# Three of four token tiles scaled on ScalarE in the second half of the states, the gate product in place, and another order of the feed-forward pieces

**Profiler page.** How to read it: one execution, slowest core, us unless ns; L and a number is a source line. 1 busy time by engine, 2 the same in 40 slices (tenths; PEclk the granted TensorE clock), 3 DMA queues, 4 the chain that set the end, 5 groups by cost and what they waited for, 6 DMA issues and landing times. The chain is left out here.

```text
span 4500.7 us, 52081 instructions
## 1 busy us (share of the span) xinstructions
PE 4104.4 (91%) x16640; PEld 2265.5 (50%) x16640; DVE 3866.1 (86%) x4705; ACT 3254.9 (72%) x5314; POOL 3484.2 (77%) x2314
## 2 busy tenths in 40 slices
PE   5889999999999999999999999999999999999976
PEld 2454555554555555555555555555555555555543
DVE  1888888898889898889888898898888998888883
ACT  3677777777777777777777777777777777777763
POOL 1878888788788788887788787887788787787782
PEclk9899999999999999999999999999999999999978
DMA  1444544544444544444544444544444544444442
GB/s 56 97 103 112 113 108 97 117 113 111 112 109 97 117 112 111 112 105 101 117 111 111 112 105 102 117 111 110 113 102 103 117 113 110 113 103 101 110 109 54
DMA packets 183890, 477.79 MB, mean 106 GB/s; under 512 B 18561, under 2 KB 18817, under 8 KB 183234
## 3 DMA queue, kind: packets, MB, share of 16 engines
q0 software_dynamic: 73728, 268.47, 31.6%
q1 hardware_dynamic: 109890, 205.99, 14.4%
HBM read 171.35 MB, written 34.60 MB: 46 GB/s over the span
## 5 line engine op out<-in xcount | busy, mean ns | idle before, releaser
L419 POOL TENSOR_TENSOR dbx<-u,b_all 128x2048 f32<-128x2048 f32 x512 | 2433.8, 4754 | 0.1
L461 ACT ACTIVATE dec<-dt,neg_a 128x512 f32<-128x512 f32 x2048 | 1411.1, 691 | 938.4 <-DVE h L590 932.4
L590 DVE TENSOR_TENSOR_SCAN h<-dec,state,dbx 128x512 f32<-128x512 f32 x1536 | 1912.8, 1272 | 113.4 <-ACT dec L461 109.1
L698 PEld LDWEIGHTS h_tok<-eye,h 128*128 128x128 f32 x8192 | 999.0, 142 | 1419.6 <-issue 715.2
L698 PE MATMUL h_tok<-eye,h 128*128 128x128 f32 x8192 | 1268.9, 279 | 310.5 <-ACT weighed L534 306.8
L746 PE MATMUL ring<-mixed,w_k 128*128 128x512 f32 x2048 | 983.7, 599 | 17.6 <-DVE mixed L645 17.6
L746 PE MATMUL ring<-w_v,key 128*128 128x512 f32 x2048 | 986.9, 593 | 0.0
L746 PE MATMUL ring<-w_r,mixed 128*128 128x512 f32 x2048 | 977.3, 593 | 0.0
L608 DVE SCALAR_TENSOR_TENSOR xs<-h_tok,bc_tok,xs 128x512 f32<-128x512 f32 x1024 | 757.6, 740 | 214.4 <-PE h_tok L698 210.3
L427 POOL DMA_DIRECT2D xs<-weighed x512 | 479.9, 937 | 376.5 <-ACT weighed L534 230.6
L534 ACT ACTIVATE weighed<-h_tok,bc_tok 128x512 f32<-128x512 f32 x1024 | 690.0, 674 | 4.4 <-PE h_tok L698 3.6
(11 more groups left out here) (46 smaller groups left out, 2057.9 us busy)
## 6 DMA issues: line engine op xcount, KB each, us to landing
xs<-weighed POOLq DMA_DIRECT2D x512, 512.0 KB, 4.8
b_all<-scratch_b SPq DMA_DIRECT2D x512, 256.0 KB, 3.3
xs<-in_x SPq DMA_DIRECT2D x32, 1024.0 KB, 7.6
out_y<-xs SPq DMA_DIRECT2D x32, 1024.0 KB, 8.2
w_k<-in_wk_t SPq DMA_DIRECT2D x1, 1024.0 KB
w_r<-in_wr_t SPq DMA_DIRECT2D x1, 1024.0 KB
w_v<-in_wv_t SPq DMA_DIRECT2D x1, 1024.0 KB
scratch_b<-bc_t SPq DMA_DIRECT2D x64, 16.0 KB
```

Of the source, the lines that this page charges most:

```text
L419: pool.tensor_tensor(dbx[:, (N * j + n) % DBX_DEEP], u[:], b_n, ALU.mult).then_inc(dbx_ready, 1)
L461: act.activation(dec[:, unit % 2], dt[:, j % 2, g], ACT.Exp, scale=neg_a[:, g, n:n + 1]).then_inc(dec_ready, 1)
L590: dve.tensor_tensor_scan(h[:, (N * j + n) % H_DEEP, g], dec[:, unit % 2], dbx[:, (N * j + n) % DBX_DEEP, g], 0.0 if j % PER_BATCH == 0 els ...
L698: ins = pe.transpose(h_tok[:, q % 2, g * P:(g + 1) * P], h[:, (N * j + m) % H_DEEP, g, t * P:(t + 1) * P], eye[:])
```

**Timings so far.**

- time, median of 3: 4500.9 us
- profiled execution, its own time: 4502.55 us
- its span: 4500.7 us
- TensorE busy: 4104.4 us, 91%
- VectorE busy: 3866.1 us, 86%
- GpSimd busy: 3484.2 us, 77%
- ScalarE busy: 3254.9 us, 72%
- mean granted TensorE clock: 0.982 of full speed

**Task.**

```
def ffn(x):                       # called with layernorm(x), result times 0.5
    x_prev = x shifted by one token
    xr = mu_r*x + (1-mu_r)*x_prev;  xk = mu_k*x + (1-mu_k)*x_prev
    r = sigmoid(xr @ W_r.T);  k = xk @ W_k.T
    return r * (square(relu(k)) @ W_v.T)

def scan(x):
    dt_r, B, C = split(x @ x_proj_w.T + b)          # 64, 16, 16 wide
    dt = softplus(dt_r @ dt_proj_w.T + dt_b)
    h[t, d, n] = exp(-dt*exp(A_log)) * h[t-1, d, n] + dt*x*B[t, n]
    return sum over n of h[t, d, n] * C[t, n]

x = x + 0.5*ffn(ln(x));  x = x + scan(ln(x));  x = x + 0.5*ffn(ln(x))
```

**Change tried.** In states 8 to 15 VectorE takes only tile 0 and ScalarE takes tiles 1, 2 and 3, which are then one transfer of three tiles. ScalarE's weighing comes in the phase of the turn itself instead of one later, and its buffers are two of three tiles instead of three of two. The product with the gate is written over the gate's own tile (`gated` goes away), and the wait on the residual addition moves from VectorE to ScalarE. The pieces have another order and other costs in the timetable; a phase can hold three entries of a table instead of two, and the norms two instead of three.

```diff
-W_DEEP = 3
+W_DEEP = 2
-WEIGH_LATER = 7
+WEIGH_LATER = 6
-STORE_AT = 5
+STORE_AT = 6
-ON_VECTOR = 2
-WEIGHED = 2
...
-ORDER = (some("K1", 0, 0, 1, 2, 3) + some("R1", 0, 0, 1, 2, 3)
-         + some("V1", 0, 0) + some("T2", 2, 0) + some("V1", 0, 1) + some("T2", 2, 1) + some("V1", 0, 2)
-         + some("T2", 2, 2, 3) + some("V1", 0, 3)
-         + some("K2", 2, 0, 1, 2, 3)
-         + some("R2", 2, 0) + some("Z", 0, 0, 1, 2, 3) + some("R2", 2, 1) + some("P", 0, 0) + some("R2", 2, 2)
-         + some("C", 0, 0) + some("D", 0, 0, 1, 2, 3) + some("R2", 2, 3)
-         + some("T1", -1, 0) + some("V2", 2, 0) + some("T1", -1, 1) + some("V2", 2, 1)
-         + some("T1", -1, 2) + some("V2", 2, 2) + some("T1", -1, 3) + some("V2", 2, 3))
-PE_COST = {"T": 0.8, "Z": 0.5, "C": 0.3}
+ORDER = (some("K1", 0, 0, 1, 2, 3)
+         + some("R1", 0, 0, 1, 2)
+         + some("V1", 0, 0)
+         + some("R1", 0, 3)
+         + some("T2", 2, 0, 1, 2)
+         + some("V1", 0, 1, 2)
+         + some("T2", 2, 3)
+         + some("V1", 0, 3)
+         + some("K2", 2, 0, 1, 2, 3)
+         + some("R2", 2, 0)
+         + some("Z", 0, 0, 1, 2, 3)
+         + some("R2", 2, 1)
+         + some("P", 0, 0)
+         + some("R2", 2, 2)
+         + some("C", 0, 0)
+         + some("D", 0, 0, 1, 2, 3)
+         + some("V2", 2, 0)
+         + some("R2", 2, 3)
+         + some("T1", -1, 0)
+         + some("V2", 2, 1)
+         + some("T1", -1, 1, 2, 3)
+         + some("V2", 2, 2, 3))
+PE_COST = {"T": 0.5, "Z": 0.7, "C": 0.3, "V": 0.7, "D": 0.8}
-SOFTPLUS_LATER = 2
+SOFTPLUS_LATER = 1
-TILES = (0, 2, 1, 3)
+SPLIT = 8
+def tiles_on_vector(m):
+    return 2 if m < SPLIT else 1
+def tile_of(unit):
+    m, q = divmod(unit, TT)
+    return (0, 2, 1, 3)[q] if m < SPLIT else q
+def on_vector(unit):
+    return tile_of(unit) < tiles_on_vector(unit // TT)
+SUMS, WEIGHED = (sum(on_vector(u) == own for u in range(4 * N)) for own in (True, False))
+def read_of(unit):
+    return sum(on_vector(u) == on_vector(unit) for u in range(unit + 1))
...
-    def place(table, at, *what, most=2):
+    def place(table, at, *what, most=3):
...
-            at = place(act, at, "N" + kind, 0, s, most=3)
+            at = place(act, at, "N" + kind, 0, s, most=2)
...
-        gated = sb("gated", [P, 2, D])
-        weighed = sb("weighed", [P, W_DEEP, 2, D])
+        weighed = sb("weighed", [P, W_DEEP, TT - 1, D])
...
-                pool.tensor_tensor(xs[:, j % RING, t], xs[:, j % RING, t], gated[:, t % 2], ALU.add).then_inc(
+                pool.tensor_tensor(xs[:, j % RING, t], xs[:, j % RING, t], gate[:, t], ALU.add).then_inc(
...
             def accumulate(j, m):
-                k = N * j + m
-                pool.wait_ge(weighed_done, WEIGHED * (k + 1))
+                k, first = N * j + m, tiles_on_vector(m)
+                pool.wait_ge(weighed_done, WEIGHED * j + read_of(TT * m + TT - 1))
+                if m == SPLIT and m > 0:
+                    pool.wait_ge(summed, SUMS * j + read_of(TT * m - 2))
                 if k > 0:
                     pool.wait_ge(landed, 16 * k)
-                pool.dma_start(xs[:, j % RING, 2:4], weighed[:, k % W_DEEP], accum_op=ALU.add).then_inc(landed, 16)
+                pool.dma_start(xs[:, j % RING, first:TT], weighed[:, k % W_DEEP, first - 1:TT - 1],
+                               accum_op=ALU.add).then_inc(landed, 16)
...
                 elif what == "R":
+                    if (at := after(TT * (ffn_number(KIND[piece[1]], j) - 1) + k + 1)) is not None:
+                        act.wait_ge(x_added, at)
                     act.activation(gate[:, k], src, ACT.Tanh, scale=0.5).then_inc(free, 1)
...
-                    if (phase - WEIGH_LATER) % 2 == 1:
+                    if not on_vector((phase - WEIGH_LATER) % PHASES):
...
-                if (at := after(TT * ffn_number(KIND[which], j) + k - 1)) is not None:
-                    dve.wait_ge(x_added, at)
-                dve.scalar_tensor_tensor(out=gated[:, k % 2], in0=gate[:, k], scalar=1.0, in1=ring[:, b],
+                dve.scalar_tensor_tensor(out=gate[:, k], in0=gate[:, k], scalar=1.0, in1=ring[:, b],
...
-                    if (phase - SUM_LATER) % 2 == 0:
+                    if on_vector((phase - SUM_LATER) % PHASES):
...
             def turn_h(it, j, unit):
-                if (at := after(2 * k + q // 2)) is not None:
-                    pe.wait_ge(weighed_done if q % 2 else summed, at)
+                before, old = (j, unit - 2) if unit >= 2 else (j - 1, unit - 2 + PHASES)
+                if before >= 0 and on_vector(old):
+                    pe.wait_ge(summed, SUMS * before + read_of(old))
+                if before >= 0 and not on_vector(old):
+                    pe.wait_ge(weighed_done, WEIGHED * before + read_of(old))
```

More of the change, by code:

```diff
@@ L490, in read_bank @@
                     if what == "C":
-                        if (at := after(ON_VECTOR * N * (j - 1))) is not None:
+                        if (at := after(SUMS * (j - 1))) is not None:
                             act.wait_ge(summed, at)
@@ L524, in weigh @@
             def weigh(it, j, unit):
-                m, q = divmod(unit, TT)
-                k, t = N * j + m, TILES[q]
-                if unit == 1:
+                m, t = unit // TT, tile_of(unit)
+                k = N * j + m
+                if read_of(unit) == 1:
                     act.wait_ge(*read_through(it, j, "C", 0))
@@ L533, in weigh @@
                     act.wait_ge(landed, 16 * (k - W_DEEP + 1))
-                act.activation(weighed[:, k % W_DEEP, t - ON_VECTOR], h_tok[:, q % 2], ACT.Copy,
+                act.activation(weighed[:, k % W_DEEP, t - 1], h_tok[:, unit % 2], ACT.Copy,
                                scale=bc_tok[:, j % 2, t, N + m:N + m + 1]).then_inc(weighed_done, 1)
@@ L595, in sum_column @@
             def sum_column(it, j, unit):
-                m, q = divmod(unit, TT)
-                t, number = TILES[q], ON_VECTOR * (N * j + m) + q // 2
+                m, t = unit // TT, tile_of(unit)
                 if unit == 0:
@@ L606, in sum_column @@
                 if m > 0:
-                    dve.wait_ge(summed, number - ON_VECTOR + 1)
+                    dve.wait_ge(summed, SUMS * j + read_of(TT * (m - 1) + 2 * t))
                 dve.scalar_tensor_tensor(
-                    out=xs[:, j % RING, t], in0=h_tok[:, q % 2], scalar=bc_tok[:, j % 2, t, N + m:N + m + 1],
+                    out=xs[:, j % RING, t], in0=h_tok[:, unit % 2], scalar=bc_tok[:, j % 2, t, N + m:N + m + 1],
                     in1=xs[:, j % RING, t], op0=ALU.mult, op1=ALU.add).then_inc(summed, 1)
@@ L616, in statistics @@
                 if step == 0 and kind == 1:
-                    dve.wait_ge(summed, ON_VECTOR * N * (j + 1))
-                if step == ON_VECTOR and kind == 1:
+                    dve.wait_ge(summed, SUMS * (j + 1))
+                if step == tiles_on_vector(N - 1) and kind == 1:
                     dve.wait_ge(landed, 16 * N * (j + 1))
@@ L688, in turn_h @@
             def turn_h(it, j, unit):
[L690 to L693, removed]
-                if (at := after(2 * k + q // 2)) is not None:
-                    pe.wait_ge(weighed_done if q % 2 else summed, at)
+                m, t = unit // TT, tile_of(unit)
+                if t == 0:
+                    pe.wait_ge(scanned, DG * (N * j + m + 1))
+                before, old = (j, unit - 2) if unit >= 2 else (j - 1, unit - 2 + PHASES)
[3 more added lines that the diff above has]
+                    pe.wait_ge(weighed_done, WEIGHED * before + read_of(old))
                 for g in range(DG):
-                    ins = pe.transpose(h_tok[:, q % 2, g * P:(g + 1) * P],
+                    ins = pe.transpose(h_tok[:, unit % 2, g * P:(g + 1) * P],
                                        h[:, (N * j + m) % H_DEEP, g, t * P:(t + 1) * P], eye[:])
```

**Forecast.** The prediction took TensorE to set the pace, closely followed by VectorE, in one ring of fixed orders. About a quarter of TensorE's 306.8 us wait, 75 us, would come back, giving 4426 us, range 4335 to 4500 us.

**After the run.** The kernel now needs 2.7% less time.

The kernel after takes 4380.6 us, the median of 4 runs (4377.71 to 4383.01), against 4501.1 us of the kernel before on the same chip (4 runs): a ratio of 0.9732, 95% interval 0.9716 to 0.9749. That is 120.5 us less; forecast were 4426 us, in a range of 4335 to 4500 us.

What follows compares the result with a forecast made beforehand.

Steps and rivals of the forecast that it cites:

- VectorE's load reaches TensorE through ScalarE's decays: ScalarE's decays wait 932.4 us for VectorE's scans, delaying weighings TensorE needs; 5.9 us a chunk less on VectorE helps.
- GpSimd's issue: Issuing transfers on GpSimd in half of the states: predicted to grow 2.5 us per chunk, covered by idle time.
- The early weighing frees the PSUM buffer sooner: ScalarE's weighing one phase earlier, right behind the turn, was to free TensorE's PSUM buffer sooner; no separate size given.
- The gate product in place: Product written over the gate's tile: predicted to take away nothing that shows among the large waits.
- a quarter of TensorE's wait for the weighing: Of TensorE's 306.8 us wait before the turns, 2.3 us a chunk or 75 us in all would come back.
- The strongest way to the other side: In states 8 to 15 added ScalarE weighings delay TensorE's turns: 87 us added, 4588 us; chance of slower 0.11.

**Why the prediction was right in its number and wrong in its cause.**

- **The main cause of the gain.** The kernel after is 120.5 us faster (4380.6 against 4501.1 us) because the feed-forward pieces stand in other phases of the timetable and the weighing comes in the phase of the turn. These two parts alone, put into the kernel before (with the store one state later), take it to 4292.8 us, 208 us less. The new order alone takes it to 4394.4 us; the early weighing adds 102 us of gain on it, but in the old order it costs 36 us (4536.9 us). The part of the change that its title names first, the third tile on ScalarE, costs 78 us in the kernel after: with two tiles in all states and the rest kept it took 4302.9 us.

- **The step that failed: VectorE's load reaches TensorE through ScalarE's decays, so 5.9 us a chunk less on VectorE give back a part of TensorE's wait.** The load did fall, from 3866.1 to 3694.2 us busy (5.4 us for each of the 32 chunks), so its size was near. But it was not what set the pace. With the third tile alone (and two buffers of three tiles) VectorE was busy 3708.7 us and the kernel took 4613.8 us, 112 us more than before. The cleanest pair is this: with three tiles weighed but a transfer of only two, VectorE was busy 3694.9 us and the time was 4301.9 us; with two tiles weighed and transferred it was busy 3843.7 us and the time was 4302.9 us. Nearly 150 us of VectorE's work moved away, 128 us of it to ScalarE, for 1 us of time. What VectorE's relief would give without ScalarE's added work was not tried.

- **The transfer was left out of the sum.** The prediction spoke only of GpSimd's issue, put at 2.5 us a chunk; that stayed at 941 ns each, in place of 937 (in the kernel after the issues of three tiles were even the shorter ones, 887 against 994 ns for two), so nothing of it came. What grew is the time to landing, 6.2 us for three tiles against 4.9 us for two. The transfers of one chunk follow one another, the weighing waits for the buffer of two states earlier, and the decay stands behind the weighing: ScalarE waited 270.7 us (before, 4.4 us ahead of the weighing for whatever cause), GpSimd 246.3 us (115.2) and VectorE's statistics 97.9 us (14.0). Cutting the transfer to two tiles, with the weighings and all else kept, gave back 79 us; so in this kernel, with its two buffers, all that the third tile costs lies in its transfer, and ScalarE's 5.4 us more a chunk cost nothing measurable net of what VectorE gained. Three buffers of three tiles were not tried; they would let a weighing wait for a transfer of one state earlier still, and might take a part of the 78 us away.

- **The early weighing frees the PSUM buffer sooner: right, but worth its price only in the new order.** Alone it cut TensorE's wait for the weighing from 306.8 to 49.8 us and the kernel was 36 us slower: a weighing right behind the turn makes ScalarE wait for TensorE (330.3 us in place of 3.6) and holds up the decays behind it, and TensorE's granted clock fell (0.970 against 0.982), for which an estimate allows up to 54 us. The two were not parted. With the new order beside it ScalarE's wait for the turn is 138.4 us, and the clock stays at 0.981. In the kernel after the weighing put back one phase cost 165 us (4545.9 us).

- **The order of the pieces had no term at all.** The prediction named it nowhere, and it gives 107 us alone. With the new list but the old costs and limits of the timetable the kernel after took 4481.8 us, 101 us more. One thing that the limits did was to spread the norms on ScalarE from three in a phase to two; only that undone took 4404.1 us, 23 us more. The rest of the 101 us lies in the phases of the other pieces and was not taken apart; the largest single loss is in state 11 (10.91 in place of 6.90 us a pass), where weighings wait for turns that stand behind TensorE's pieces and three norms follow them; nor were the new list and the new costs tried each alone in the kernel before.

- **The gate product in place shows no gain**, as forecast: with it, and two buffers of weighed tiles in place of three, the kernel with two tiles took 4302.9 us, without it and with three buffers 4292.8 us. The two were not tried apart.

- **Why the number held.** By luck. The forecast was that a quarter of TensorE's wait for the weighing, 75 us of 306.8, would come back; that was a guess at a size and not a reading. In the kernel after two thirds of that wait are gone (102.4 us are left), and other waits took part of it back. Sums that the forecast did not contain came out in its range: 208 us for order and early weighing, less 78 for the third tile and 10 for the remaining parts, are the 120 us measured. The strongest way to the other side, that the added weighings hold up TensorE's turns for 87 us, was near in size, but by another path: the third tile did cost 78 us, by its transfer, and the other parts paid for it.

**What to carry to other kernels.**

When every engine runs a fixed program and all wait for one another, less work on a busy engine need not give time; ask which instruction stands behind which wait in the same program, and move those. Judge the parts of a change one by one and also in pairs: here one part cost 36 us alone and gave 102 us beside another. When work goes to an engine whose result a transfer carries, put the time to landing and the number of buffers into the sum, not the time of the issue. And before a small difference is put down to an order of instructions, compare the granted clock of both kernels.

**What the runs showed of the hardware.**

An adding transfer with a third tile (768 KB in place of 512) took 1.3 us more to land, 6.2 against 4.9 us, while its issue on GpSimd did not grow (941 and 937 ns). Within the kernel after the issues of three tiles took 887 ns on the mean and those of two 994 ns.

In the kernel with the early weighing alone TensorE's granted clock was 0.970 over the span, against 0.982 before. Between 300 and 4100 us it fell 33 times to 1.2 GHz, for 112.6 us in all, each time within 1.5 us of the end of a wait of 1.9 to 2.2 us in which TensorE did nothing (33 of 55 such waits); one of these waits was for VectorE's sum (2.21 us), and four matmuls of 128x512 behind it took 3.54 us in place of 1.88. Before, the clock stood at 2.4 GHz all through that time.

A load of an activation table took 1283 ns on ScalarE; around the softplus shown above the instructions behind both loads started within 0.02 us of their ends.
